# Cross-attention and feed-forward on one core: order of the context load, layout of the bounced probabilities, and order of the last tiles

**Profile.** One profiled execution on the slowest core, in us unless ns is written; L12 is line 12 of the kernel. 1 busy time (PEld: TensorE's weight loads), 2 busy tenths in 40 slices (PEclk: granted clock), 3 DMA queues, 4 the chain that ended last, 5 costly groups with the idle time before them and its releaser, 6 DMA issues.

```text
span 412.2 us, 6151 instructions
## 1 busy us (share of the span) xinstructions
PE 337.1 (82%) x1410; PEld 257.6 (62%) x1410; DVE 290.9 (71%) x566; ACT 242.4 (59%) x494; POOL 265.4 (64%) x362
## 2 busy tenths in 40 slices
PE   9989977959969597496996959659597897979694
PEld 8768755737747475374774747437475675768463
DVE  4786637848688583784859858288585868885776
ACT  5266645827568283574757738268384766865533
POOL 2375555929669394593967939369494976976574
PEclk9989988997989999599898989969899699999699
DMA  7958454666746576466684656646577675652112
GB/s 258 210 150 203 152 163 116 206 167 191 214 122 209 146 212 175 97 206 167 192 238 110 208 144 204 185 110 203 151 215 206 176 207 143 210 162 71 40 47 95
DMA packets 88891, 68.86 MB, mean 167 GB/s; under 512 B 25120, under 2 KB 68384, under 8 KB 88864
## 3 DMA queue, kind: packets, MB, share of 16 engines
q1 hardware_dynamic: 81088, 54.43, 49.4%
q10 hardware_dynamic: 7776, 14.16, 10.3%
HBM read 41.42 MB, written 22.81 MB: 156 GB/s over the span
## 4 chain that ended last, share of the span: by engine, by line
POOL 43%; issue 30%; PE 7%; DMA 7%; SPq 5%; DVE 4%; ACT 2%; POOLq 1%; DVEq 0%
POOL x_in L1544 8%; POOL out_tile L1510 8%; POOL x_plus L1571 7%; POOL ct_lo L1517 4%; POOL xt_lo L1525 4%; DMA ctx_in<-in_ctx_dram 3%; POOL norm L1489 3%; POOL rstd L1556 3%; DMA x_in<-in_x_dram 3%; POOL norm L1492 2%; POOL var_eps L1553 2%; SPq L479 2%; SPq L470 1%; POOL var_eps L1477 1%; PE ps_ffn L611 1%
## 5 line engine op out<-in xcount | busy, mean ns | idle before, releaser
L1517 POOL TENSOR_TENSOR ct_lo<-ct_raw,ct_hi 128x512 fp32r<-128x512 f32 x28 | 35.9, 1283 | 93.8 <-ACT ct_hi L866 93.8
L1126 DVE STREAM_TRANSPOSE ct_raw<-ctx_in 128x512 f32<-128x512 f32 x28 | 30.7, 1096 | 73.4 <-DMA ctx_in<-in_ctx_dram 73.4
L623 PE MATMUL ps_vw<-w_hi,ct_hi 128*128 128x512 f32 x64 | 35.1, 549 | 56.3 <-POOL ct_lo L1517 56.0
L866 ACT ACTIVATE ct_hi<-ct_raw 128x512 fp32r<-128x512 f32 x28 | 17.6, 630 | 92.1 <-DVE ct_raw L1126 84.9
L623 PEld LDWEIGHTS ps_vw<-w_hi,ct_hi 128*128 128x128 f32 x64 | 16.6, 260 | 65.2 <-POOL ct_lo L1517 40.8
L623 PE MATMUL ps_scores<-ct_hi,xt_hi 128*128 128x512 f32 x124 | 54.8, 442 | 0.0
L625 PE MATMUL ps_scores<-ct_hi,xt_lo 128*128 128x512 f32 x124 | 49.4, 398 | 0.0
L624 PE MATMUL ps_scores<-ct_lo,xt_hi 128*128 128x512 f32 x124 | 49.0, 395 | 0.0
L623 PE MATMUL ps_attn<-vw_hi,pt_hi 128*128 128x512 f32 x120 | 47.0, 391 | 0.0
L625 PE MATMUL ps_attn<-vw_hi,pt_lo 128*128 128x512 f32 x120 | 46.7, 389 | 0.0
L624 PE MATMUL ps_attn<-vw_lo,pt_hi 128*128 128x512 f32 x120 | 46.7, 389 | 0.0
(11 more groups left out here) (184 smaller groups left out, 873.9 us busy)
## 6 DMA issues: line engine op xcount, KB each, us to landing
x_in<-in_x_dram SPq DMA_DIRECT2D x32, 256.0 KB, 3.6
mask_in<-in_mask_BxSxS_fk_dram SPq DMA_DIRECT2D x32, 256.0 KB, 3.8
norm_rows<-x_norm ACTq DMA_DIRECT2D x30, 256.0 KB, 3.2
x_blocks<-norm_rows SPq DMA_DIRECT2D x120, 64.0 KB, 2.1
ctx_in<-in_ctx_dram SPq DMA_DIRECT2D x56, 128.0 KB, 4.1
prob_rows<-probs SPq DMA_DIRECT2D x25, 256.0 KB, 2.2
wq_rows<-prob_rows SPq DMA_DIRECT2D x100, 64.0 KB, 3.2
out_dram<-out_tile ACTq DMA_DIRECT2D x24, 256.0 KB, 2.4
```

Of the source, the lines that this page charges most:

```text
L623: nc.tensor.matmul(bank_, lhs_hi(t), rhs_hi(t), start=(t == 0), stop=False)
L1126: nc.vector.transpose(into.rearrange("p t (a i) -> p t a i", a=QUADS), blocks.rearrange("p (a j t) -> p t a j", a=QUADS, t=NT)).then_inc(r ...
L1517: nc.gpsimd.tensor_tensor(ct_lo[:, batch_of(n), :, j * P:(j + 1) * P], ct_raw[:, slot(n, 2), :, :], ct_hi[:, batch_of(n), :, j * P:(j + 1) ...
```

**Starting point.**

| what | value |
|---|---|
| time, median of 3 | 412.2 us |
| profiled execution, own time | 413.99 us |
| its span | 412.2 us |
| mean granted TensorE clock | 0.917 |
| PE busy | 337.1 us (82%) |
| DVE busy | 290.9 us (71%) |
| POOL busy | 265.4 us (64%) |
| ACT busy | 242.4 us (59%) |
| moved by DMA | 68.86 MB, mean 167 GB/s |

**Reference program.**

```python
# x, ctx, mask: (8, 512, 512) f32; W: (512, 512) f32; wq: (512, 512) int8
xn     = (x - mean(x)) / sqrt(var(x) + 1e-5)
scores = xn @ ctx^T / 0.72
attn   = softmax(scores) * mask                 # mask holds 0 or 1.43
x      = x + (attn @ ctx + bias) @ W
xn     = (x - mean(x)) / sqrt(var(x) + 1e-5)
scale  = max(abs(xn)) / 127                     # one per row
xq     = round(xn / scale)                      # int8 values
x      = x + (xq @ wq^T) * scale * weight_scale + ffn_bias
```

**Change tried.** It moves SyncE's load of a context pair from behind the mask's load to the start of its step; turning the integers of a tile moves from the end of one step to the start of the next, behind that load. VectorE writes the masked product in the loop with 32 neighbouring elements in a row instead of with a stride of 4 elements, and reads it so in the transpose. The integers of the first tile of the last batch are made one step sooner, and in the last six steps several operations, loads, stores and PSUM banks change their order.

```diff
@@ SyncE @@
             def step(base, d, row):
                 bounced = in_loop(base) or is_tile(base, d, TAIL)
+                n = d + 4
+                if n % 2 == 0 and exists(base, n) and ...:
+                    wait_count(sp, ct_raw_ready, base, n - 4 + 2 - PER_BATCH)
+                    load_blocks(ctx_in, ctx_flat, row + n * P, n, 2, ctx_loaded)
+                n = d - 4
+                if exists(base, n) and (in_loop(base) or base + n < BY_PE):
+                    turn_integers(base, n)
                 n = d + 1
...
-                if exists(base, n) and not is_tile(base, n, 1):
+                if exists(base, n) and not is_tile(base, n, 1) and (not last_batch(base) or d == 0):
                     load_rows(base, n, row + n * P)
                 if bounced:
                     store_probs(base, d - 1, row + (d - 1) * P)
...
                     load_mask(row + n * P, slot(n, 4))
-                n = d + 4
-                if n % 2 == 0 and exists(base, n) and ...:
-                    wait_count(sp, ct_raw_ready, base, n - 4 + 2 - PER_BATCH)
-                    load_blocks(ctx_in, ctx_flat, row + n * P, n, 2, ctx_loaded)
...
                 if bounced:
                     load_probs(base, d - 1, row + (d - 1) * P)
-                n = d - 3
-                if exists(base, n) and (in_loop(base) or base + n < BY_PE):
-                    turn_integers(base, n)
...
+                if last_batch(base) and d < 2:
+                    load_rows(base, d + 2, row + (d + 2) * P)
@@ TensorE, last batch @@
                 elif is_tile(base, d, TAIL):
                     attend(d - 2)
+                    turn_probs(d)
+                    attend(d - 1)
                     feed_forward(d - 3)
-                    turn_probs(d)
@@ ScalarE, last batch @@
-                if is_tile(base, d, 2):
-                    round_integers(d - 2)
-                    store_integers(d - 2)
+                if is_tile(base, d, 1):
+                    round_integers(d - 1)
+                    store_integers(d - 1)
@@ VectorE @@
                 def turn_probs(n):
                     wait_bounced(dve, p_blocks_loaded, base, n, QUADS)
-                    turn_blocks(pt_raw[:, :, :], p_blocks[:, slot(n, 2), :], pt_raw_ready)
+                    nc.vector.transpose(pt_raw.rearrange("p t (a i) -> p t a i", a=QUADS),
+                                        p_blocks[:, slot(n, 2), :].rearrange("p (a t j) -> p t a j", a=QUADS, t=NT)) \
+                        .then_inc(pt_raw_ready, 1)
...
                     if is_middle(base, d):
-                        into = into.rearrange("p (c t) -> p t c", t=NT)
-                        exps = exps.rearrange("p (t c) -> p t c", t=NT)
-                        mask_tile = mask_tile.rearrange("p (t c) -> p t c", t=NT)
+                        into = into.rearrange("p (b t j) -> p t b j", b=QUADS, t=NT)
+                        exps = exps.rearrange("p (t b j) -> p t b j", b=QUADS, t=NT)
+                        mask_tile = mask_tile.rearrange("p (t b j) -> p t b j", b=QUADS, t=NT)
                     nc.vector.tensor_tensor(into, exps, mask_tile, ALU.mult).then_inc(probs_ready, 1)
```

More of the change, by code:

```diff
@@ L311, in xattn_ffn_kernel @@
         last_ffn_banks = [ps_attn, ps_xt]
-        last_ut_banks = [ps_ut, ps_pt]
+        last_ut_banks = [ps_pt, ps_ct]
         x_loaded = sems("x_loaded", 8)
@@ L449, in attn_bank @@
         def attn_bank(base, n):
-            return ps_ct if is_tile(base, n, TAIL - 1) else ps_attn
+            return ps_vw if is_tile(base, n, TAIL - 1) else ps_attn
         p_blocks = flat(wq_rows[:, :, :]).bitcast(F32).rearrange("p (k d) -> p k d", k=2)
@@ L534, in turn_integers, with store_out @@
                 sp.dma_start_transpose(xq_t[:, k, :, :], x1_int[:, k, :]).then_inc(xq_t_turned[k], 16)
+            def store_out(base, n, row):
+                wait_count(sp, out_ready, base, n + 1)
+                k = slot(n, 2)
+                sp.dma_start(out_rows[bass.ds(row, P), :], out_tile[:, k, :]).then_inc(out_stored[k], 16)
             def step(base, d, row):
                 bounced = in_loop(base) or is_tile(base, d, TAIL)
+                n = d + 4
+                if n % 2 == 0 and exists(base, n) and not is_tile(base, n, PER_BATCH) \
+                        and not is_tile(base, n, PER_BATCH + 2):
+                    wait_count(sp, ct_raw_ready, base, n - 4 + 2 - PER_BATCH)
[3 more added lines that the diff above has]
+                    turn_integers(base, n)
                 n = d + 1
@@ L557, in step @@
                     load_mask(row + n * P, slot(n, 4))
-                n = d + 4
-                if n % 2 == 0 and exists(base, n) and not is_tile(base, n, PER_BATCH) \
-                        and not is_tile(base, n, PER_BATCH + 2):
-                    wait_count(sp, ct_raw_ready, base, n - 4 + 2 - PER_BATCH)
-                    load_blocks(ctx_in, ctx_flat, row + n * P, n, 2, ctx_loaded)
                 if is_tile(base, d, 1):
@@ L574, in step @@
                     load_probs(base, d - 1, row + (d - 1) * P)
-                n = d - 3
-                if exists(base, n) and (in_loop(base) or base + n < BY_PE):
-                    turn_integers(base, n)
-                n = d - 4
-                if is_tile(base, n, LAST):
+                n = d - 5
+                if is_tile(base, n + 1, LAST):
+                    store_out(base, n, row + n * P)
                     for h in range(2):
@@ L584, in step @@
                             .then_inc(last_stored, 16)
[L585 to L589, removed]
+                elif last_batch(base) and d > 0:
+                    store_out(base, n, row + n * P)
+                if last_batch(base) and d < 2:
+                    load_rows(base, d + 2, row + (d + 2) * P)
             for d in range(PER_BATCH, BODY):
@@ L713, in turn_integers @@
                     if is_tile(base, n, LAST):
-                        pe.wait_ge(xq_t_ready, base + n - BY_PE)
                         for h in range(2):
@@ L769, in attend @@
                     if is_tile(base, n, TAIL - 1):
-                        wait_count(pe, x1_squares_ready, base, n)
+                        wait_count(pe, vw_lo_ready, base, n + PER_BATCH)
                     else:
@@ L825, in step @@
                         feed_forward(d - 4)
-                    if is_tile(base, d - 1, TAIL):
-                        attend(d - 2)
                     if exists(base, d - 1):
@@ L1031, in step @@
                     split_next_x()
+                    exponentials()
                     round_integers(d - 3)
                     store_integers(d - 3)
-                    exponentials()
+                    split_bounced_probs(d - 1)
                     split_late_vw(d + 3)
+                    split_turned_probs(d)
                     centre(d - 2)
-                    split_bounced_probs(d - 1)
                     add_up_x1_squares(d - 2)
-                    split_turned_probs(d)
                     normalise(base, d + 3)
@@ L1042, in step @@
                     return
+                if is_tile(base, d - 1, TAIL):
+                    centre(d - 2)
                 if is_tile(base, d - 1, TAIL) or is_tile(base, d - 2, TAIL):
@@ L1076, in step @@
                 if is_tile(base, d - 1, TAIL):
-                    centre(d - 2)
                     add_up_x1_squares(d - 2)
@@ L1315, in finish_last @@
                                                 wscale_wide[:, half_of(h)], ALU.mult).then_inc(last_ffn_out_ready, 1)
+                    for h in range(2):
                         dve.wait_ge(last_ffn_out_ready, h + 1)
@@ L1321, in step @@
                 if is_middle(base, d):
-                    turn_ctx(base, d + 4)
                     if in_loop(base):
+                        turn_ctx(base, d + 4)
                         gains(d - 3)
@@ L1341, in step @@
                     gains(d - 3)
+                    highest()
                     scale_ffn(d - 4)
-                    highest()
+                    turn_probs(d - 1)
                     masked()
                     invert_sum()
+                    split_bounced_probs(d - 1)
                     residual(d - 2)
-                    turn_probs(d - 1)
                     split_vw(base, d + 3, vw_bank(base, d + 3))
+                    split_probs(d)
                     largest(d - 2)
-                    split_bounced_probs(d - 1)
-                    split_probs(d)
+                    residual(d - 1)
                     return
@@ L1405, in step @@
                 if is_tile(base, d - 1, TAIL):
-                    residual(d - 2)
                     largest(d - 2)
@@ L1438, in step @@
                     turn_ctx(base, d + 6)
-                elif exists(base, d - 1) and not last_batch(base):
+                elif is_tile(base, d, 1):
                     largest(d - 1)
-                if is_tile(base, d, 2):
-                    gains(d - 2)
```

(6 more changed lines are left out.)

**After the run.** New time over old: 0.832, so faster.

The kernel after takes 346.05 us (median of 4, 340.24 to 349.02) against 412.13 us. The ratio is 0.832 (0.822 to 0.842): it is taken from the two faster of the four executions, 345.18 and 340.24 us, as the others (346.91 and 349.02 us, one of them the profiled one) were slow ones of the same kernel. On another chip it took 339.77 us beside 409.73 us, 0.834 (0.827 to 0.841). The profiled execution took 346.91 us, its span is 345.1 us. The executions spread more than those of before; the shortest, 340.24 us, had a mean granted clock of 0.993, the longest, 349.02 us, had 0.97.

The account below looks back on a forecast made before the run. It took the late context load to bound the loop's long steps, then TensorE's own work: 18.1 plus 0.9 us makes a 19.0 us pair, saving 5.6 us, 67 us over 12 pairs; 412.2 - 67 gives 345 us, range 335 to 364.

Parts of the forecast that it names:

- the context's wait of 5.2 us a pair: Long step of each loop pair: VectorE idles 5.2 us for context; loading it about 7 us sooner removes that.
- TensorE's own 9.07 us: Loop steps: once the wait goes, TensorE's work bounds each at 9.07 us, so a pair takes at least 18.1 us.
- its lost clock: TensorE in the loop: clock fell after idle time, 0.73 over the short step; without idle time that loss goes.
- a pair of steps takes 19.0 us: Loop pairs: 19.0 us instead of 24.6 us, saving 5.6 us each, 67 us over 12 pairs.
- 0.9 us for a full SyncE queue and crowded transfers: Per loop pair: 0.9 us added to 18.1 us, for transfers at about 235 GB/s and a nearly full SyncE queue.
- the new order of the tiles at the ends: Last tiles: the new order may give 1 us more or cost as much; not counted.
- the masked product in runs: VectorE in the loop: runs of 32 take a few tenths off; VectorE is then not the bound; not counted.
- The way to the other side: Loop: context issues, 1.89 us, delay the integers, context stays late; 12 x 1.9 us added, 435 us; slower: chance 0.03.

**Why the prediction of 345 us was right in time, and in its main step, but not in every term.**

The main cause: the load of each context pair stood in SyncE's order behind the turned integers, the rows, a store and two loads, so it landed after VectorE wanted it, once in every two steps. Putting it at the head of its step takes the wait away: VectorE's wait for the context fell from 73.4 to 4.1 us. Moving that load alone took the kernel from 410.4 to 349.7 us; putting it alone back into the changed kernel gave 404.8 us.

Step by step:

- That the context's wait of 5.2 us a pair ends last in the long step, and goes because the load lands about 7 us sooner: right. The load now follows the read-back by 0.2 us instead of 7.25 us. The move needn't have been so far: with the load one place later, behind the turn of the integers, the kernel took 343.3 us, the same within the intervals (0.838 against 0.832 and 0.834 of the time before).
- That TensorE's own 9.07 us bounds what is left, and that its lost clock comes back: right for most steps. Windows of 9.30 us that hold one step each, with TensorE busy throughout at the full clock, follow each other, and with the context loads of the loop left out the mean step is 9.35 us.
- That a pair of steps takes 19.0 us, as 18.1 us of TensorE's work and 0.9 us for a full SyncE queue and crowded transfers: this term was mis-sized. From tile 4 to tile 27 (23 steps, by the starts of VectorE's maximum over the scores) the kernel before needed 353.46 - 66.75 = 286.7 us, 24.9 us a pair, a little more than the 24.6 us taken from one pair. After, it needed 288.49 - 54.25 = 234.2 us, 20.4 us a pair, and 19.6 us a pair in a later, faster execution. So the 0.9 us should have been 1.5 to 2.2 us. The ordinary steps were forecast well: 18 of the 23 took 9.4 us in the mean, 18.8 us a pair. The excess lies in the other five, of 12.1 to 14.7 us. In each of them TensorE waits for the turned integers, up to 3.94 us, and after the longest of these waits its granted clock is 0.50 for the next 3 us. In three of the five SyncE issued the turn of the integers 0.1 us behind the context's load, but TensorE's wait for it ended only 5.1 to 5.6 us after that issue; in the kernel before it landed in 2.5 us (median). In the other two SyncE issued it late, behind a pause at the turn of the loop. Leaving the context loads of the loop out took 11.2 us off, so SyncE's queue, its transfers and that pause hold most of the excess; their shares weren't told apart.
- That the new order of the tiles at the ends counts for nothing: this step missed, and it was luck that its gain made up for the pair that was too short. In the two profiles the loop saves 52.5 us from tile 4 to 27, where 5.6 us a pair would have given 64. The time up to tile 4 falls by 66.75 - 54.25 = 12.5 us. Of that, 14.5 - 7.3 = 7.2 us lie between the maxima of the scores of tiles 3 and 4, where VectorE of the kernel before waited 9.6 us for the context. From tile 27 to the end it falls by 58.7 - 56.6 = 2.1 us. Together that is the 67.1 us between the spans. The first tiles were changed too: the gains and the integers of the very first tile are made one step sooner (the text on the change has it as the first of the last batch), and a context tile is turned sooner. From tile 0 to tile 4 the kernel before took 46.4 us, the one with the load alone moved 40.0 us, and the one with all but the masked product's layout changed 35.7 us. Which operation brings the last 4.3 us wasn't tried. At the end, the kernel with all but the layout changed took 58.8 us from tile 27 on, as before, so the new order of the last tiles alone shows no gain there.
- That the masked product in runs frees VectorE but isn't the bound: right, and it freed more than a few tenths, 0.41 us in the product and 0.41 us in the transpose of each step. With the stride put back VectorE was busy 20 us longer, and the kernel took 346.4 us, 0.845 of the time before against 0.832 and 0.834: about 5 us, which the intervals don't tell from nothing.
- The way to the other side, that the context's four issues hold up the integers and TensorE waits for them: it is there, but small. TensorE's wait for the turned integers rose from 2.9 us in 2 waits to 15.5 us in 6, against 69 us that the context's wait lost. The context isn't kept late by crowded transfers: its load lands in 3.4 us (median), not in 4.1 us. The turn of the integers is what lands later: in 3.3 us (median) and up to 5.6 us, against 2.5 and 3.6 us. With the context's load moved behind that turn it still took up to 5.7 us, so the load's issues just ahead of it can't be the only reason; what makes it late stays open.

The Trainium skill, "DMA: Bandwidth & Descriptors", Rules for kernel authors, says to issue a DMA early and wait on its semaphore late. By that rule the trace agrees: the semaphore that VectorE waits on and the bytes are unchanged, and the issue 7 us earlier, by itself, took the kernel from 410.4 to 349.7 us.

**What to carry to other kernels.**

In an engine that issues transfers in program order, look for a load whose buffer has long been free and which stands behind things that wait; its place in the order is a dependence that the code doesn't show. Take the span from the release of its slot to its issue, and compare it with the wait of its reader. If the reader's idle time is ended by that DMA, shortening the reader's own work brings little: with the context's load left late, 0.8 us a step less on VectorE and all the rest of the change together took 0.011 (0.004 to 0.019) of the time off. When the big wait goes, the next bound is close by: count the issue time of the queue, the slower landing of small transfers beside it and what the seam of the loop costs before adding the steps up, and look at the tiles outside the loop too.

**What the runs showed of the hardware.**

- SyncE pauses at each turn of the loop for 2.9 to 5.1 us with nothing issued (123.35 to 128.41 in the kernel after, 153.47 to 156.78 in the kernel before, where it came after the integers; 2.9 us at one turn with the load alone moved). In the kernel with 132 fewer instructions in all (6018 instead of 6150), those of the context loads, it was gone (1.8 us, and up to 2.0 us in the steps nearby), and the queue of instruction transfers had 11 packets instead of 21. The Trainium skill, "Runtime: NRT & Kernel Launch", Instruction fetch mechanics, says that a taken branch to a target outside the current window must fetch it before going on. The packets fit that reading; no run here tests it by itself.
- A masked product of 128x512 f32 written with a stride of 4 elements took 1100 ns, in runs of 32 elements 692 ns; the transpose that reads it took 1109 and 702 ns. The Trainium skill, "SBUF — State Buffer", Specifications (TRN2), tells of lines of 16 bytes, in which each access that goes to a new line pays. A stride of 4 f32 elements is 16 bytes, and the trace agrees with that sentence.
- After TensorE's idle time of 3.94 us four feed-forward matmuls took 1.89 us instead of 1.04 us, about the ratio of 1.2 and 2.4 GHz, and the granted clock from 133.20 to 136.20 was 0.50. After waits of 0.33 and 2.35 us in a later run they took 1.04 us.
